# Local attention: where VectorE issues the two copies that make the shifted tokens of a block

**Trace summary.** The page is one execution under the profiler, slowest core; times in us unless marked ns, Lnnn a source line. Parts: engine busy times, 40 slices in busy tenths (PEclk is TensorE's granted clock), DMA queues, the critical chain, the costliest instruction groups (busy, mean ns, idle before and its releaser), DMA issues. The chain is left out here.

```text
span 3353.7 us, 40354 instructions
## 1 busy us (share of the span) xinstructions
PE 2649.4 (79%) x11792; PEld 1104.5 (33%) x11792; DVE 2280.5 (68%) x3158; ACT 1804.1 (54%) x3138; POOL 735.4 (22%) x501
## 2 busy tenths in 40 slices
PE   5577657759999879998857887888788877887786
PEld 1222222236656335666321223222222232223332
DVE  3998499847666356765348785878587858785244
ACT  5333633346656435665435675667556755675353
POOL 1677067734332023432020000000000000000111
PEclk8788778879999989999987999799979997999898
DMA  1332033200000000000011001000110011000100
GB/s 41 114 106 76 10 113 106 75 33 1 1 1 1 27 7 1 1 1 1 0 34 50 2 2 49 35 2 2 42 42 2 2 39 45 2 2 20 44 13 13
DMA packets 29738, 97.09 MB, mean 29 GB/s; under 512 B 5684, under 2 KB 6816, under 8 KB 26912
## 3 DMA queue, kind: packets, MB, share of 16 engines
q1 hardware_dynamic: 28944, 92.38, 8.0%
q10 hardware_dynamic: 576, 2.10, 0.2%
HBM read 81.49 MB, written 12.98 MB: 28 GB/s over the span
## 5 line engine op out<-in xcount | busy, mean ns | idle before, releaser
L1474 ACT ACTIVATE d_PT<-d_ps 128x512 f32<-128x512 f32 x1024 | 562.6, 595 | 295.7 <-PE d_ps L1310 291.1
L1538 DVE TENSOR_REDUCE d_mx<-d_ps 128x1 f32<-128x1024 f32 x512 | 599.6, 1219 | 126.3 <-PE d_ps L1289 126.1
L1289 PE MATMUL d_ps<-d_KS,d_QS 96*128 96x512 bf16 x1024 | 354.4, 435 | 78.6 <-DVE d_mx L1538 53.8
L1310 PE MATMUL d_ps<-d_QS,d_KS 128*128 128x512 bf16 x1024 | 358.4, 394 | 56.1 <-ACT d_PT L1474 43.7
L212 PE MATMUL m_ps<-m_hC,m_ident 128*128 128x512 f32 x512 | 298.8, 720 | 121.7 <-POOL m_hC L203 115.4
L344 ACT ACTIVATE m_ps<-m_dt,m_neg_a 128x512 f32<-128x512 f32 x256 | 176.9, 692 | 306.5 <-DVE m_hs L448 212.3
L1829 POOL MEMSET f_mean_w<- 128x128 f32 x1 | 0.2, 209 | 1371.9 <-POOLq L1173 1371.9
L1319 PE MATMUL d_ps<-d_PT,d_Vd 128*32 128x512 f32 x2048 | 279.7, 620 | 11.8 <-ACT d_craw L1469 9.0
L203 POOL TENSOR_TENSOR m_hC<-m_hs,m_Cs 128x1024 f32<-128x1024 f32 x86 | 203.4, 2370 | 255.9 <-DVE m_hs L448 232.3
L628 POOL TENSOR_TENSOR l_t<-l_t 128x512 f32<-128x512 f32 x128 | 162.2, 1268 | 410.4 <-DVE l_t L949 410.4
L661 PE MATMUL l_ps<-l_wqk,l_hT 128*128 128x512 f32 x256 | 148.2, 662 | 95.7 <-DVE l_hT L933 87.3
(11 more groups left out here) (319 smaller groups left out, 4715.6 us busy)
## 6 DMA issues: line engine op xcount, KB each, us to landing
m_Cs<-m_scratch_c SPq DMA_DIRECT2D x64, 512.0 KB, 3.8
m_xpad<-m_scratch_b SPq DMA_DIRECT2D x32, 512.0 KB, 4.8
d_KS<-d_scratch_qk SPq DMA_DIRECT2D x16, 576.0 KB
d_QS<-d_scratch_qk SPq DMA_DIRECT2D x48, 192.0 KB
d_scratch_qk<-d_PT SPq DMA_DIRECT2D x30, 256.0 KB, 3.0
xT<-in_xT SPq DMA_DIRECT2D x4, 512.0 KB, 3.6
l_tab<-in_l_tables SPq DMA_DIRECT2D x2, 1024.0 KB, 4.9
summed<-d_PT ACTq DMA_DIRECT2D x4, 512.0 KB, 8.2
```

The source lines that it names most:

```text
L1289: mm = pe.matmul(ps[:, 2 + 2 * (k % 2) + c], QS[0:KQ, h, i * P:(i + 1) * P], KS[0:KQ, h, c * HALF:(c + 1) * HALF], start=True, stop=True)
L1310: pe.matmul(ps[:, e % 2], KS[:, h, kb * P:(kb + 1) * P], QS[:, h, c * HALF:(c + 1) * HALF], start=True, stop=True).then_inc(st_mm, 1)
L1474: act.activation(PT[:, n % 2, h4, c * HALF:(c + 1) * HALF], ps[:, e % 2], ACT.Exp).then_inc(exp_a, 1)
L1538: dve.tensor_reduce(mx[:, k:k + 1], banks(2 + 2 * (k % 2)), AX_X, ALU.max).then_inc(max_v, 1)
```

**Timings so far.**

| what | us |
|---|---|
| time, median of 3 runs (lowest to highest) | 3363.92 (3361.38 to 3369.82) |
| profiled execution: its time, its span | 3355.48, 3353.7 |
| busy: TensorE matmul, VectorE, ScalarE, GpSimd | 2649.4 (79%), 2280.5 (68%), 1804.1 (54%), 735.4 (22%) |
| L944, 128 times: busy, idle before it until ScalarE's L812 | 88.5, 145.6 |
| TensorE busy in 1350 to 1450, granted clock | 92.10, 1.00 |

**Task.**

```python
h = shift_token(x)               # upper half of the features comes from the token before
q, k, v = split(h @ wqkv)
q = l2norm(q) * qs;  k = l2norm(k) * ksc
q, k = rotary_xpos(q, k)
o = local_attention(q, k, v)     # each window of 64 sees itself and the one before, causal
x = x + o @ wo
h = layernorm(shift_token(x));  a, g = split(h @ w1 + b1);  x = x + (a * gelu(g)) @ w2 + b2
```

**Modification.** The call of `shift_tokens` in VectorE's loop moves. Before, it stood behind the subtraction of the pass whose w is even (s = w + 9 odd), for the block that the next pass projects. After, it stands in the pass before that one, with w odd (s even), between the rotation and the sum of squares, for the block that is projected two passes later. The number of copies, their shapes and all other engines' programs are the same.

```diff
                         if w + PROJ < NW:
                             rotate(n0 + w + PROJ)
+                            if w % 2 == 1 and w + PROJ + 2 < NW:
+                                shift_tokens((n0 + w + PROJ + 2) // 2)
                             sum_squares(n0 + w + PROJ)
                         if 0 <= w + SCORE < NW:
                             shift_max(n0 + w + SCORE)
-                        if w % 2 == 0 and w + PROJ + 1 < NW:
-                            shift_tokens((n0 + w + PROJ + 1) // 2)
                         if 0 <= w + WEIGH < NW:
                             normalise(n0 + w + WEIGH)
```

**Outcome.** Change in run time: +2.7%.

The changed kernel took 3456.78 us (median of 4 runs, 3453.71 to 3458.63) against 3366.87 us before (median of 4, 3361.38 to 3370.08): slower, ratio 1.0268, 95% interval 1.0249 to 1.0286, or 89.9 us more. The profiled execution took 3453.71 us.

The account below looks back on a forecast made before the run. The prediction took a loop through VectorE and ScalarE to bound the kernel: 56 x 0.98 = 55 us more, 8 us less at the heads, 3364 + 47 = 3411 us, range 3380 to 3476; slower 0.90.

Parts of the forecast that it names:

- The loop through VectorE and ScalarE sets the pace: Where the change acts: VectorE-ScalarE loop binds; copies cost nothing behind the subtraction, bare about 0.5 us per block before sum of squares.
- The first copy waits for GpSimd's second scaling: Between rotation and sum of squares: VectorE reaches the copies at 1543.12, GpSimd's scalings end 1543.73, first copy ends near 1543.82.
- The second copy follows about 0.25 us later: After the first copy, on the loop: second ends about 0.25 us later, so sum of squares starts about 0.98 us late.
- side case: Between the two copies: GpSimd's next addition, about 1.26 us, gets in; loss about 2 us per block, time near 3470.
- 28 blocks of each layer pay: Outside the layer heads: some 28 blocks in each of two layers lose 0.98 us, 55 us more.
- The heads gain 4 us per layer: Head of each layer, about three blocks: projection waits for copies, would start about 1.6 us earlier; 4 us per layer.
- Nothing is gained from the earlier projection in the steady stretch: Steady blocks: next block's square waits for ScalarE's own order, not for the projection; no gain counted there.
- The way to "not slower": Loop's real limit is the projection, freed from maximum, subtraction and copies; 0.3 us gained per block, about 3345 us.

**Why the prediction was right in direction and too small.**

Main cause: the two copies were put where VectorE is on the loop that sets the pace, and where GpSimd is in the middle of its scalings, with its addition queued behind them. The first copy waits for the scaling to end (0.69 us instead of 0.21), the second for the whole addition (1.20 us instead of 0.23). That costs 1.95 us in each of 44 half-steps, 85.8 us of the 91.6 us that the attention of both layers grew by; the kernel went from 3366.87 to 3456.78 us. What shows that the copies wait for GpSimd: with GpSimd's additions and scalings cut to an eighth the changed kernel took 3373.83 us, and with GpSimd's work whole but the copies written as reductions, which took 0.27 and 0.28 us beside it, 3373.42 us, against 3362.36 us before in those runs. The same cut of GpSimd's work in the kernel before left its steady half-steps as they were (3358.45 us). The other part of the cause, the place on the loop, shows in the copies issued just as early but behind the subtraction: the steady half-steps kept their old length.

- *The loop through VectorE and ScalarE sets the pace; delay between the rotation and the sum of squares is paid in full, and behind the subtraction the copies cost nothing.* Right in the 44 steady half-steps. A delay of 1.93 us ahead of the sum of squares made the half-step 1.95 us longer, and with the copies early but behind the subtraction the steady half-steps kept 5.29 and 5.68 us.
- *The first copy waits for GpSimd's second scaling and ends 0.09 us behind it.* Right: by the rows it ended 0.09 us after the scaling. The Trainium skill, "SBUF — State Buffer", section "Who interferes with whom", says that VectorE's copies and multiplications by a constant (`tensor_scalar`) can enter a two-port mode, in which VectorE and GpSimd share a pair of ports that one of them holds for a whole instruction while the other blocks, and that a reduction does not contend. The traces here agree in what waits: 0.69 and 1.20 us for the multiplications by a constant, 0.27 and 0.28 us for reductions in the same place; the mode itself stands in no row.
- *The second copy follows about 0.25 us later, so a block loses 0.98 us.* This is the step that failed. GpSimd's addition starts as soon as the scaling ends, 0.15 us ahead of the second copy, which then waits for all of it: 1.95 us instead of 0.98. The prediction named this as a side case, at 2 us per block and near 3470 us, and took the other for the likelier. With that addition alone cut to an eighth, the growth of the half-step fell from 1.95 to 1.01 us, close to the 0.98 of the forecast, and the time to 3390.70. That the side case's 3470 lies near the measured time is in part luck: it charged 2 us to 56 half-steps where 44 paid, 24 us too much, and left out the growth of the odd half-steps and of those with the output projection, 12.8 and 3.0 us.
- *28 blocks of each layer pay.* 22 of each layer do, 44 in all. The six half-steps of each layer that hold the output projection were 8.13 us long before: TensorE's eight matmuls for it alone take 3.70 us there, and the square waited for the projection behind them. These grew by 0.26 us each, 3.0 us in all.
- *The heads gain 4 us per layer.* Right: 9.3 us for both, 1.61 us in each of three half-steps per layer, where the prediction had 1.6 us.
- *Nothing is gained from the earlier projection in the steady stretch.* Right for the ordinary half-steps, wrong for the twelve with the output projection: with the copies early and the second one no longer caught by the whole addition, those became 0.49 to 0.50 us shorter (6.0 to 6.1 us in all, also with the first copy still waiting). In the changed kernel this gain was buried under the copies.
- *Not in the sum at all:* the odd half-steps grew by 12.8 us. Because the exponential came late, TensorE sat idle (2.55 us in one pass), its granted clock fell from 1.00 to 0.50, that is from 2.4 to 1.2 GHz, and eight score matmuls took 1.91 us instead of 1.06. The clock fell around 32 of the 56 odd half-steps, and these alone were longer, by 0.32 to 0.69 us. It did not fall behind every such gap: 12 half-steps with gaps of 2.02 to 2.55 us kept clock and length, and why is open. With the addition cut short TensorE's gaps were 1.6 us, the clock fell in two half-steps alone, behind gaps of 2.2 us, and this cost was down to 1.2 us: it came with the longer wait.
- *The way to "not slower", that the projection's own wait was the limit,* was true only at the heads and at the output-projection steps. Early copies off the loop took 3344.94 us against 3364.79, a gain of 0.6% (interval 0.4% to 0.75%), so that the idea behind an earlier issue was sound and the chosen gap was not.

Put together as the prediction should have had it: 44 x 1.95 + 3.0 + 12.8 - 9.3 - 0.7 = 91.6 us, where it had 56 x 0.98 - 8 = 47 us.

**What to carry to other kernels.**

When instructions are moved on VectorE, look at what GpSimd runs and has queued at that moment, not only at whether VectorE's successor can bear their bare length: two short copies beside a busy GpSimd cost four times their 0.5 us. Two copies in a row are two chances to be caught, the second by an instruction that was not yet running when the first was issued. To issue work earlier, take the earliest gap in which the engine waits for another one (here behind the subtraction, beside ScalarE's exponential), not the earliest point at which the data are there.

**What the runs showed of the hardware that was not expected.**

- Either engine can be the one that waits. At the head of the changed kernel's first layer both cases stand within 9 us (timeline):

```profile
710.38 1.35 POOL L628 TENSOR_TENSOR l_t<-l_t 128x512 f32<-128x512 f32 x1 [7.68 <-DVE l_t L949]
710.38 0.23 DVE L933 TENSOR_SCALAR l_hT<-l_xw 64x128 f32<-64x128 f32 x1
...
718.60 1.26 POOL L628 TENSOR_TENSOR l_t<-l_t 128x512 f32<-128x512 f32 x1 [0.62 <-DVE l_t L949]
...
718.68 1.27 DVE L933 TENSOR_SCALAR l_hT<-l_xw 64x128 f32<-64x128 f32 x1
```

  At 710.38, where both start together by the rows, the copy took its bare 0.23 us and the addition 1.35 instead of 1.26; at 718.60 the addition was 0.08 us ahead and the copy took 1.27 us. So here the copy that started level with GpSimd's instruction went free, and the one 0.08 us behind it waited for all of it.
- Where a copy was already waiting, and GpSimd had its next instruction queued, GpSimd's next one still came ahead of VectorE's second copy in every steady pass (1.19 to 1.21 us there, bare 0.23).
- A copy of 64 x 128 fp32 written as a maximum over an axis of length one took 0.27 us instead of 0.21 and ran beside GpSimd without any wait.
